# Feed-forward stages of a resident six-stage kernel: units of one tile, or of two tiles with idle matmuls

## The chip, the cores and the metric

One core of a Trainium2 chip runs the whole program. The metric is the device time of one execution in microseconds.

## The reference, cut to what matters

Eight sequences of 512 rows and 128 columns pass through six blocks: mixture of experts, attention with 16 heads, the same mixture again, a gated feed-forward block with quantised operands, attention with one head, and the same feed-forward block again. The feed-forward block is what the change is about:

```python
def fp4_quant_dequant(x):
    xb = x.reshape(shape[:-1] + (shape[-1] // 16, 16))
    scale = jnp.max(jnp.abs(xb), axis=-1, keepdims=True) / 6.0
    scale = jnp.maximum(scale, jnp.float32(1e-12))
    xn = xb / scale
    idx = jnp.searchsorted(_MID, jnp.abs(xn))
    q = _GRID[idx] * jnp.sign(xn) * scale
    return q.reshape(shape)
...
gate = fp4_linear(x, w_gate)
y = fp4_linear(x, w_up)
h = jax.nn.silu(gate) * y
return fp4_linear(h, w_down)
...
x = x + 0.5 * _L1_ffn_ref(_layernorm(x, axis=-1), L1_ffn_w_gate, L1_ffn_w_up, L1_ffn_w_down)
```

## The kernel before, in words

The activations stay in SBUF (`x_res`, 8 batches of 4 tiles of 128 rows); the stages `moe0 attn0 moe1 ffn0 attn1 ffn1` follow one another, each engine running its own program, tied together by semaphores that count up. A stage handles two batches per turn: `steps` (L475) unrolls the first and the last turn and loops over the two between. Weights are quantised once, during the first stage. No planner orders the work; the order on each engine is that of the loop body, written out by hand.

In a feed-forward stage a step `j` is one tile of 128 rows. TensorE (`ffn_tensor`, L1356) multiplies the transposed input by the gate and up weights into banks 0 to 3, transposes the quantised product of tile `j-3` (L1382), at a batch's last tile the next batch's quantised input (L1363, bank 7), and multiplies tile `j-3` by the down weights (L1390). ScalarE (`ffn_scalar`, L1303) evaluates Silu (L1315), copies the transposed results out of PSUM (L1309, L1329), does one step of the quantising chain (L243), and normalises the next batch into `yn` (L368). VectorE (`ffn_vector`, L1194) multiplies the up projection by Silu (L1186), does most of the quantising chain, adds the output to `x` (L1214) and takes the statistics of the next batch (L348, L355). GpSimd (`ffn_gpsimd`, L1269) does the two multiplications of the chain by the inverse scale (L241) and by the scale (L246), and the powers of the statistics (`ln_rstd`, L371).

The chain, `quant_steps` (L225), has ten steps: largest magnitude in each block of 16 (L237), scale (L238), scale nudged up (L239), reciprocal (L240), multiplication (L241, GpSimd), the exponent's leading bits by a mask (L242), an affine step that makes of them the constant to round with (L243, ScalarE), addition and subtraction of it (L244, L245), multiplication by the scale (L246, GpSimd):

```python
lambda: vec.tensor_scalar(exp.bitcast(I32), val.bitcast(I32), 0x40800000, None, ALU.bitwise_and),
lambda: nc.scalar.activation(exp, exp, ACT.Identity, scale=MAGIC / 2, bias=magic[:, :]),
lambda: vec.tensor_tensor(val, val, exp, ALU.add),
lambda: vec.tensor_tensor(val, val, exp, ALU.subtract),
```

It is run for each tile's product (352 wide) and, spread over the first two tiles of a batch, for the next batch's normalised input (512 wide). In the body VectorE interleaves the chain of tile `j` with that of `j-1`, and the statistics stand before a batch's third tile (L1222). GpSimd's order in a step is: statistics' powers, multiplication of tile `j`, of the input, final multiplication of tile `j-1`, of the input (L1282). The last turn of the stage ahead prepares the first batch of a feed-forward stage (`next_stats`, `next_quantise`, L413 to L447), and the feed-forward stage that of the attention behind it (`next_rstd`, `next_norm_vector`).

## Time and profile before

| | us |
|---|---|
| median of 3 runs (lowest, highest) | 1472.49 (1468.18, 1475.03) |
| the profiled execution | 1473.64 |
| its span | 1471.9 |
| first feed-forward stage, 1053.92 to 1208.30 | 154.38 |
| second, 1308.00 to 1462.70 | 154.70 |

A row of a profile names an engine (PE is TensorE, PEld its weight loads, DVE VectorE, ACT ScalarE, POOL GpSimd), the line, the operation and the tiles, `out<-in`. Times are microseconds from the span's start, or nanoseconds where marked. The clock (PEclk) is the share of TensorE's full rate of 2.4 GHz. A stretch runs from one time to another; busy times in it are sums of what lies inside. An instruction's length includes what it waits for once it has begun. All buffers of the feed-forward stages are parts of one tensor and so are called `arena`.

### The profile page before, as it was taken

The numbers are of one execution on the slowest core, as the hardware profiler recorded it, in microseconds if no ns is written. First come the engines' busy times: TensorE is split into PE (matmuls) and PEld (weight loads), VectorE is DVE, ScalarE is ACT, GpSimd is POOL, SyncE is SP. The second block draws the span as 40 slices with busy tenths as digits, with TensorE's granted clock in tenths as the row PEclk, the third lists the DMA queues.
The fourth block names the chain that finished last, engine by engine and source line by source line (L and its number), as shares of the span: only waits on it lengthen the run. The fifth ranks groups of instructions, "written<-read, shape, count | busy, mean of one in ns | idle before, by whom it ended". The sixth has DMA issues, their size and how long they took to land. (4 is left out here: it accounts for less than half of the span.)

```text
span 1471.9 us, 22429 instructions
## 1 busy us (share of the span) xinstructions
PE 1289.4 (88%) x5818; PEld 769.6 (52%) x5818; DVE 977.7 (66%) x3054; ACT 738.8 (50%) x1913; POOL 305.9 (21%) x407
## 2 busy tenths in 40 slices
PE   4999998899999999999999699999867678866675
PEld 4666665454555555555554366666444445644453
DVE  4566665566666666666665366666599976669895
ACT  3444443366676666666667244444444434344442
POOL 1000001111121112112111000000166641126663
PEclk8999999799999999999999899999988989988887
DMA  8222221000000000000000122222000000000002
GB/s 228 72 80 80 78 81 36 1 1 1 1 1 1 2 2 0 1 0 1 1 1 1 44 73 86 79 72 88 23 1 1 1 0 1 1 1 0 1 0 57
DMA packets 32407, 44.11 MB, mean 30 GB/s; under 512 B 3944, under 2 KB 14384, under 8 KB 32304
## 3 DMA queue, kind: packets, MB, share of 16 engines
q1 hardware_dynamic: 32304, 42.97, 9.7%
q8 instruction: 36, 0.59, 0.2%
q14 instruction: 67, 0.55, 0.1%
HBM read 40.60 MB, written 2.36 MB: 29 GB/s over the span
## 5 line engine op out<-in xcount | busy, mean ns | idle before, releaser
L995 DVE CUSTOM_DVE_ANT_0 bank<-bank,mask_kq 128x512 f32<-128x512 f32 (+3 forms) x512 | 238.7, 519 | 189.9 <-PE bank L870 189.9
L1097 ACT ACTIVATE arena<-bank,nmax 128x512 f32<-128x512 f32 (+3 forms) x512 | 264.4, 525 | 158.2 <-DVE nmax L995 154.0
L646 ACT ACTIVATE hbuf<-tbuf 128x512 f32<-128x512 f32 x256 | 161.4, 633 | 251.3 <-DVE tbuf L544 247.7
L544 DVE SCALAR_TENSOR_TENSOR tbuf<-bank,wb 128x512 f32<-128x512 f32 x256 | 175.3, 691 | 160.0 <-PE bank L750 144.5
L757 PE MATMUL bank<-hbuf,downT 128*128 128x512 f32 x512 | 264.1, 599 | 11.5 <-ACT hbuf L646 11.5
L748 PE MATMUL bank<-yT_hi,upT_hi 128*128 128x512 f32 x256 | 184.9, 722 | 0.7 <-DVEq L321 0.7
L870 PE MATMUL bank<-q,k 64*128 64x512 f32 (+3 forms) x1024 | 175.0, 461 | 2.1 <-ACT arena L1097 1.2
L1154 POOL TENSOR_TENSOR vscaled<-arena,rinv 128x512 f32<-128x512 f32 x64 | 66.8, 1044 | 445.4 <-DVE rinv L1000 445.4
L879 PE MATMUL bank<-arena,vscaled 128*64 128x512 f32 (+3 forms) x1024 | 152.0, 439 | 0.0
L870 PEld LDWEIGHTS bank<-q,k 64*128 64x128 f32 x1024 | 89.1, 188 | 85.3 <-issue 37.4
L1390 PE MATMUL bank<-fdT,arena 128*128 128x128 f32 x384 | 70.7, 329 | 66.9 <-ACT arena L1329 66.7
L387 POOL TENSOR_SCALAR rstd_pow<-mv 128x4 f32<-128x4 f32 x48 | 11.2, 234 | 546.3 <-DVE mv L355 544.4
L243 ACT ACTIVATE arena<-arena,magic 128x352 f32<-128x352 f32 (+2 forms) x81 | 50.5, 623 | 137.8 <-DVE arena L242 137.7
L757 PEld LDWEIGHTS bank<-hbuf,downT 128*128 128x128 f32 x512 | 96.9, 190 | 36.8 <-ACT hbuf L646 13.5
L879 PEld LDWEIGHTS bank<-arena,vscaled 128*64 128x64 f32 x1024 | 67.8, 136 | 88.9 <-issue 79.6
L1097 ACT ACTIVATION_READ_ACCUMULATOR arena<-bank,nmax 128x1 f32 x512 | 102.4, 200 | 0.0
L749 PE MATMUL bank<-yT_lo,upT_hi 128*128 128x512 f32 x256 | 102.2, 399 | 0.0
L750 PE MATMUL bank<-yT_hi,upT_lo 128*128 128x512 f32 x256 | 101.6, 397 | 0.0
L1390 PEld LDWEIGHTS bank<-fdT,arena 128*128 128x128 f32 x384 | 56.9, 222 | 83.4 <-ACT arena L1329 74.6
L241 POOL TENSOR_TENSOR arena<-arena,binv 128x352 f32<-128x352 f32 x64 | 62.6, 979 | 106.0 <-DVE binv L240 106.0
L853 PE MATMUL bank<-yT_hi,qkvT_hi 128*128 128x512 f32 x128 | 69.2, 541 | 11.2 <-DVE q L987 11.2
L748 PEld LDWEIGHTS bank<-yT_hi,upT_hi 128*128 128x128 f32 x256 | 49.4, 193 | 52.8 <-issue 46.0
(167 smaller groups left out, 2219.9 us busy)
## 6 DMA issues: line engine op xcount, KB each, us to landing
wb<-w_scratch SPq DMA_DIRECT2D x128, 256.0 KB, 3.1
out_dram<-x_res SPq DMA_DIRECT2D x1, 2048.0 KB, 8.7
arena<-in_L_attn_W_qkv_dram SPq DMA_DIRECT2D x3, 512.0 KB, 8.4
arena<-in_L_ffn_w_down_dram SPq DMA_DIRECT2D x1, 1024.0 KB, 7.1
arena<-in_L_attn_W_o_dram SPq DMA_DIRECT2D x1, 512.0 KB, 6.8
x_res<-in_L_attn_x_dram SPq DMA_DIRECT2D x1, 256.0 KB, 2.7
w_scratch<-wT SPq DMA_DIRECT2D x16, 16.0 KB, 1.4
arena<-in_L_ffn_w_down_dram SPq DMA_DIRECT2D x1, 176.0 KB, 3.3
```

The lines of the kernel that those rows point to most:

```text
L544: nc.vector.scalar_tensor_tensor(tbuf[g % 3][:, :], bank[g % 3][:, :], 0.0, wb[g // CPE % WBR][:, :], ALU.max, ALU.mult).then_inc(s["t"], 1)
L646: nc.scalar.activation(hbuf[g % 3][:, :], tbuf[g % 3][:, :], ACT.Square).then_inc(s["h"], 1)
L748: nc.tensor.matmul(o, upT_hi[:, c, :], yT_hi[n][:, :], start=True, stop=False)
L749: nc.tensor.matmul(o, upT_hi[:, c, :], yT_lo[n][:, :], start=False, stop=False)
L750: nc.tensor.matmul(o, upT_lo[:, c, :], yT_hi[n][:, :], start=False, stop=True).then_inc(s["u"], 1)
L757: nc.tensor.matmul(bank[3 + n % 2][:, :], downT[:, c, :], hbuf[g % G % 3][:, :], start=c == 0, stop=c == CH - 1)\
L853: nc.tensor.matmul(o, qkvT_hi[:, c, ws], yT_hi[n % 2][:, :], start=True, stop=False)
L870: nc.tensor.matmul(bank[(c + h) % 4][:, 0:S - kt * P], k2[g % 2][HALF[h], ks], q2[g % 2][HALF[h], qs], start=True, stop=True).then_inc(s[" ...
L879: last = nc.tensor.matmul(bank[5][h * DH:(h + 1) * DH, kt * P:S], vscaled[g % 2][:, 2 * kt + h, :], prob[g % 2][:, h, ROWS[kt]:ROWS[kt + 1 ...
L995: nc.vector.tensor_tensor_reduce(bank[c % 4][:, 0:w], bank[c % 4][:, 0:w], mask_kq[:, 0:w], -1.0, FAR, ALU.add, ALU.min, nmax[g % 2][:, m: ...
L1097: nc.scalar.activation(prob[g % 2][:, h, ROWS[kt]:ROWS[kt + 1]], bank[c % 4][:, 0:S - kt * P], ACT.Exp, scale=-1.0, bias=nmax[g % 2][:, m: ...
L1390: last = nc.tensor.matmul(bank[5 + j % 2][:, 0:D], f_qT[j % 2][:, c, :], fdT[:, c, :], start=c == 0, stop=c == FT - 1)
```

## The change

A unit of two tiles (`UW = 2`) takes the place of a tile in the feed-forward stages: every elementwise instruction covers 704 elements, with PSUM as one tensor so that an instruction can span two banks; the banks of gate and up are no longer doubled. A batch has two units, so a turn has four. The chain has nine steps: the mask and the affine step give way to an absolute value on ScalarE into bfloat16, and the two fused steps on VectorE take its maximum with the rounding constant themselves. `yn` is doubled, and the input's last step counts on a semaphore of its own (`xf`). The statistics of batch `n+1` and their powers move from the third tile of a batch to the end of its first unit; on GpSimd they stand behind that unit's multiplications. After gate and up, after the transposes, and after down TensorE runs a matmul of the identity by the gate weights into bank 7, which nothing reads. The order of each body is new. The chain of the weights stays.

```diff
 
-        bank = [psum(f"bank{i}", [P, 512]) for i in range(8)]
+        banks = psum("bank", [P, 8, 512])
...
+        def grid_steps(y, val, mag, q, mx, nsc, nud, inv):
...
+            return [
+                lambda: nc.vector.tensor_reduce(mx[:, 0:blocks], yb, AX, ALU.max, apply_absolute_value=True),
+                lambda: nc.vector.tensor_scalar(nsc[:, 0:blocks], mx[:, 0:blocks], -1.0 / 6.0, -1e-12, ALU.mult, ALU.min),
+                lambda: nc.vector.tensor_scalar(nud[:, 0:blocks], mx[:, 0:blocks], NUDGE / 6.0, NUDGE * 1e-12, ALU.mult, ALU.max),
+                lambda: nc.vector.reciprocal(inv[:, 0:blocks], nud[:, 0:blocks]),
+                lambda: nc.gpsimd.tensor_tensor(vb, yb, over(inv), ALU.mult),
+                lambda: nc.scalar.activation(mag, val, ACT.Abs, scale=2.0 ** 22),
+                lambda: nc.vector.scalar_tensor_tensor(val, mag, MAGIC, val, ALU.max, ALU.add),
+                lambda: nc.vector.scalar_tensor_tensor(val, mag, MAGIC, val, ALU.max, ALU.subtract),
+                lambda: nc.gpsimd.tensor_tensor(q_out, q_in, q_over, ALU.mult),
             ]
...
         def ln_norm_scalar(act, s, T, n):
             act.wait_ge(s["rstd"], T.of(1, n + 1))
-            act.wait_ge(s["yT"], T.of(1, n))
+            if n:
+                act.wait_ge(s["yT"], T.of(1, n - 1))
             for t in range(TPB):
-                nc.scalar.activation(yn[:, t, :], x[:, T.tile(n, t), :], ACT.Identity, scale=rstd[:, t:t + 1],
+                nc.scalar.activation(yn_pair[n % 2][:, t, :], x[:, T.tile(n, t), :], ACT.Identity, scale=rstd[:, t:t + 1],
                                      bias=shift[:, t:t + 1]).then_inc(s["yn"], 1)
...
-        JF = 2 * TPB
-        LAG = 3
-        CHAIN = QSTEPS
...
+        UPB = TPB // UW
+        JF = 2 * UPB
+        CHAIN = 9
...
+        def h_steps(u):
+            b = u % 2
+            product = lambda: nc.vector.tensor_tensor(units(f_h[b]), pair(2), units(f_sg[b]), ALU.mult)
+            return [product] + grid_steps(f_h[b], f_v[b], f_a, f_q[b][:, :, 0:F], bmax[b], bscale[b], bnudged[b], binv[b])
+
+        def x_steps(n):
+            y = yn_pair[n % 2][:, :, :].rearrange("p t d -> p (t d)")
+            return grid_steps(y, f_xv, f_xa, f_x, xmax, xscale, xnudged, xinv)
...
+            def product(T, u, first, last):
+                dve.wait_ge(s["sg"], T.at(JF, u + 1))
+                dve.wait_ge(s["u"], T.at(JF, u + 1))
+                if active(u - 2, JF, first, last):
+                    dve.wait_ge(s[f"hc{u % 2}"], chain_at(T, u - 2, CHAIN))
+                h_steps(u)[0]().then_inc(s[f"hc{u % 2}"], 1)
...
+            def h_step(T, u, k, first):
+                dve.wait_ge(s[f"hc{u % 2}"], chain_at(T, u, k))
+                if k == 2 and (u >= 2 or not first):
+                    dve.wait_ge(s["hq"], T.at(JF, u - 1))
+                h_steps(u)[k]().then_inc(s[f"hc{u % 2}"], 1)
...
+            def add_out(T, u):
+                dve.wait_ge(s["o"], T.at(JF, u + 1))
+                xs = x[:, bass.ds(T.tile(0, UW * u), UW), :]
+                nc.vector.scalar_tensor_tensor(xs, bank[6][:, 0:UW * D].rearrange("p (w d) -> p w d", w=UW), 0.5, xs,
+                                               ALU.mult, ALU.add).then_inc(s["acc"], 1)
...
             def body(T, first, last):
...
-                for j in range(JF + LAG + 1 if last else JF):
...
-                    if not last and t == TPB - 2:
-                        ln_stats(dve, s, T, n + 1, F_LINKS)
...
+                for u in range(JF + 3 if last else JF):
+                    n, t = u // UPB + 1, u % UPB
+                    follows = u < JF and not (last and n == 2)
+                    if last and u == UPB + 1:
+                        next_stats(dve, name, s, T, s["acc"], Turn(0, 2, base).of(UPB, 1))
+                    if last and u == UPB + 2:
                         next_norm_vector(dve, name, s, T)
...
                     if follows and t == 0:
                         x_step(T, n, 0)
...
+                        x_step(T, n, 1)
                         x_step(T, n, 2)
...
+                        x_step(T, n, 3)
                     if follows and t == 1:
...
+                        x_step(T, n, 6)
+                    if u < JF:
+                        product(T, u, first, last)
+                    if follows and t == 1:
+                        x_step(T, n, 7)
+                    if u < JF:
+                        h_step(T, u, 1, first)
+                    if active(u - 1, JF, first, last):
+                        h_step(T, u - 1, 7, first)
+                    if u < JF:
+                        h_step(T, u, 2, first)
+                        h_step(T, u, 3, first)
+                        h_step(T, u, 4, first)
+                    if active(u - 1, JF, first, last):
+                        h_step(T, u - 1, 8, first)
+                    if active(u - 3, JF, first, last):
+                        add_out(T, u - 3)
+                    if not last and t == 0:
+                        ln_stats(dve, s, T, n + 1, F_LINKS)
...
+                pool.wait_ge(s["xq"], T.of(XSTEPS - 1, n, k))
+                if k == 8:
+                    pool.wait_ge(s["yT"], T.of(1, n))
+                x_steps(n)[k]().then_inc(s["xf" if k == XSTEPS - 1 else "xq"], 1)
...
             def body(T, first, last):
...
-                    if not last and t == TPB - 2:
-                        ln_rstd(pool, s, T, n + 1, shifted=True)
...
+                for u in range(JF + 1 if last else JF):
+                    n, t = u // UPB + 1, u % UPB
+                    follows = u < JF and not (last and n == 2)
                     if follows and t == 0:
                         x_part(T, n, 4)
...
                     if follows and t == 1:
...
+                        x_part(T, n, 8)
+                    if u < JF:
+                        h_part(T, u, 5, first)
+                    if active(u - 1, JF, first, last):
+                        h_part(T, u - 1, 9, first)
+                    if not last and t == 0:
+                        ln_rstd(pool, s, T, n + 1, shifted=True)
+                    if last and u == UPB + 1:
+                        next_rstd(pool, name, s, T)
...
+                nc.scalar.activation(f_xT[n % 2], bank[0][:, :], ACT.Copy).then_inc(s["xT"], 1)
...
+            def magnitude_h(T, u, first):
+                act.wait_ge(s[f"hc{u % 2}"], chain_at(T, u, X_ACT + 1))
+                if u >= 1 or not first:
+                    act.wait_ge(s[f"hc{(u - 1) % 2}"], chain_at(T, u - 1, CHAIN))
+                h_steps(u)[X_ACT + 1]().then_inc(s[f"hc{u % 2}"], 1)
...
+                for u in range(JF + 2 if last else JF):
+                    n, t = u // UPB + 1, u % UPB
+                    follows = u < JF and not (last and n == 2)
+                    if u < JF:
+                        silu(T, u, first)
+                    if active(u - 1, JF, first, last):
+                        magnitude_h(T, u - 1, first)
+                    if follows and t == 0:
+                        magnitude_x(T, n)
+                    if active(u - 2, JF, first, last):
+                        copy_h(T, u - 2, first)
+                    if not last and t == UPB - 1:
+                        ln_norm_scalar(act, s, T, n + 1)
+                    if follows and t == UPB - 1:
                         copy_x(T, n)
...
+            def transpose_x(T, n, silus):
+                pe.wait_ge(s["xf"], T.of(1, n + 1))
                 pe.wait_ge(s["xT"], T.of(1, n))
+                pe.wait_ge(s["sg"], silus)
                 for t in range(TPB):
-                    last = nc.tensor.transpose(bank[7][:, t * P:(t + 1) * P], f_x[:, t * P:(t + 1) * P], ident[:, :])
+                    last = nc.tensor.transpose(bank[0][:, t * P:(t + 1) * P], f_x[:, t * P:(t + 1) * P], ident[:, :])
                 last.then_inc(s["yT"], 1)
...
+            def gate_up(T, u, first):
+                if u % UPB == 0:
+                    pe.wait_ge(s["xT"], T.of(1, u // UPB, 1))
+                xt = [f_xT[u // UPB][:, (u % UPB * UW + w) * P:(u % UPB * UW + w + 1) * P] for w in range(UW)]
+                if u >= 1 or not first:
+                    pe.wait_ge(s["sg"], T.at(JF, u))
+                for w in range(UW):
+                    last = nc.tensor.matmul(bank[w][:, 0:F], xt[w], fgT[:, :], start=True, stop=True)
+                last.then_inc(s["g"], 1)
+                if u >= 1 or not first:
+                    pe.wait_ge(s[f"hc{(u - 1) % 2}"], chain_at(T, u - 1, 1))
+                for w in range(UW):
+                    last = nc.tensor.matmul(bank[2 + w][:, 0:F], xt[w], fuT[:, :], start=True, stop=True)
+                last.then_inc(s["u"], 1)
...
+            def transpose_h(T, u):
+                pe.wait_ge(s["hq"], T.at(JF, u + 1))
+                pe.wait_ge(s["hTc"], T.at(JF, u))
+                for w in range(UW):
+                    for c in range(FT):
+                        last = nc.tensor.transpose(bank[4 + w][:, c * P:(c + 1) * P], f_q[u % 2][:, w, c * P:(c + 1) * P],
+                                                   ident[:, :])
...
+            def down(T, u):
+                pe.wait_ge(s["hTc"], T.at(JF, u + 1))
+                pe.wait_ge(s["acc"], T.at(JF, u))
+                for w in range(UW):
+                    for c in range(FT):
+                        last = nc.tensor.matmul(bank[6][:, w * D:(w + 1) * D], f_qT[u % 2][:, w, c, :], fdT[:, c, :],
+                                                start=c == 0, stop=c == FT - 1)
                 last.then_inc(s["o"], 1)
 
+            def idle_matmul():
+
+                nc.tensor.matmul(bank[7][:, 0:F], ident[:, :], fgT[:, :], start=True, stop=True)
+
             def body(T, first, last):
-                for j in range(JF + LAG if last else JF):
...
+                for u in range(JF + 3 if last else JF):
+                    n, t = u // UPB + 1, u % UPB
+                    follows = u < JF and not (last and n == 2)
+                    if u < JF:
+                        gate_up(T, u, first)
+                    idle_matmul()
+                    if active(u - 2, JF, first, last):
+                        transpose_h(T, u - 2)
+                    if follows and t == UPB - 1:
+                        transpose_x(T, n, T.at(JF, u + 1))
+                    idle_matmul()
+                    if active(u - 3, JF, first, last):
+                        down(T, u - 3)
+                    idle_matmul()
```

## Rows read from the trace of the kernel before

**Rows 1.** Mean per stretch of the whole stages and of six batches in each; columns as printed.

```profile
core 0: us, PE busy (x) PEld busy (x) DVE busy (x) ACT busy (x) POOL busy (x), PEclk, DMA share, GB/s
1053.92:1208.30 154.38, 104.17 (x448) 68.63 (x448) 133.37 (x407) 65.22 (x140) 86.92 (x108) 0.86 0.00 1
1072.60:1181.16 108.56, 76.39 (x338) 51.07 (x339) 99.42 (x299) 49.59 (x109) 66.72 (x82) 0.89 0.00 1
1308.00:1462.70 154.70, 105.76 (x451) 69.59 (x450) 131.94 (x396) 65.84 (x140) 86.08 (x106) 0.85 0.00 1
1327.34:1436.87 109.53, 77.17 (x338) 51.71 (x339) 99.39 (x299) 50.21 (x109) 67.24 (x83) 0.87 0.00 1
```

**Rows 2.** VectorE's groups by shape, 1072.60 to 1181.16: busy us, mean ns, idle before.

```profile
L242 DVE TENSOR_SCALAR arena<-arena 128x352 int32<-128x352 int32 x24 | 17.1, 714 | 1.4 <-POOL arena L241 1.4
L245 DVE TENSOR_TENSOR arena<-arena 128x352 f32<-128x352 f32 x24 | 14.9, 623 | 0.0
L244 DVE TENSOR_TENSOR arena<-arena 128x352 f32<-128x352 f32 x25 | 13.0, 522 | 0.0
L1186 DVE TENSOR_TENSOR arena<-bank,arena 128x352 f32<-128x352 f32 x24 | 12.6, 524 | 6.6 <-ACT arena L1315 4.0 <-PE bank L1376 0.8
L237 DVE TENSOR_REDUCE bmax<-arena 128x22 f32<-128x352 f32 x24 | 12.1, 506 | 0.0
L240 DVE RECIPROCAL binv<-bnudged 128x22 f32<-128x22 f32 x25 | 7.1, 284 | 0.0
...
L238 DVE TENSOR_SCALAR bscale<-bmax 128x22 f32<-128x22 f32 x24 | 4.2, 174 | 0.0
...
L237 DVE TENSOR_REDUCE xmax<-yn 128x32 f32<-128x512 f32 x6 | 4.0, 673 | 0.0
```

**Rows 3.** Instructions in order of time: start us, length us, engine, line.

```profile
1121.68 1.10 POOL L241 TENSOR_TENSOR arena<-arena,binv 128x352 f32<-128x352 f32 x1 [1.50 <-DVE binv L240]
...
1122.06 1.70 DVE L245 TENSOR_TENSOR arena<-arena 128x352 f32<-128x352 f32 x2
```

**Rows 4.** Order of time: a batch's statistics on VectorE, its powers on GpSimd.

```profile
1123.69 0.86 DVE L348 BATCH_NORM_STATS2 st<-x_res 128x6 f32 x4
...
1125.09 0.18 DVE L355 BATCH_NORM_AGGREGATE mv<-st 128x2 f32<-128x6 f32 x1 [0.33 <-issue]
...
1125.50 0.23 POOL L387 TENSOR_SCALAR rstd_pow<-mv 128x4 f32<-128x4 f32 x1
...
1127.73 0.39 POOL L391 TENSOR_TENSOR shift<-shift,minus_one 128x4 f32<-128x4 f32 x1 [0.18 <-POOL shift L390]
```

**Rows 5.** Line 241 over the whole span: ns least/median/most, first and last start.

```profile
L241 POOL TENSOR_TENSOR arena<-arena,binv x64: 780/937/1150, 1063.4 to 1454.6; 128x352 f32<-128x352 f32 x64
L241 POOL TENSOR_TENSOR arena<-yn,xinv x16: 1051/1054/1062, 1038.9 to 1428.9; 128x512 f32<-128x512 f32 x16
```

**Rows 6.** Order of time on TensorE at full clock (two records make one matmul).

```profile
1122.00 0.74 PEld L1390 LDWEIGHTS bank<-fdT,arena 128*128 128x128 f32 x6 [0.82 <-ACT arena L1329]
...
1122.77 0.76 PE L1373 MATMUL bank<-fgT,f_xT 128*128 128x352 f32 x2
...
1123.37 0.76 PE L1376 MATMUL bank<-fuT,f_xT 128*128 128x352 f32 x2
...
1124.46 0.31 PEld L1382 LDWEIGHTS bank<-ident,arena 128*128 128x128 f32 x3 [0.90 <-POOL arena L246]
```

**Rows 7.** Short stretches with TensorE's granted clock; columns as in rows 1.

```profile
1112.00:1114.00 2.00, 0.00 (x0) 0.00 (x0) 1.28 (x6) 2.00 (x6) 1.02 (x2) 1.00 0.00 0
1114.00:1118.00 4.00, 3.73 (x11) 2.71 (x12) 3.68 (x13) 1.27 (x3) 1.49 (x2) 0.57 0.00 0
1128.00:1132.00 4.00, 3.67 (x12) 2.26 (x10) 3.41 (x10) 2.16 (x6) 2.15 (x4) 0.57 0.00 0
1139.00:1140.00 1.00, 0.27 (x3) 0.03 (x1) 0.96 (x5) 1.00 (x3) 0.00 (x0) 1.00 0.00 0
```

**Rows 8.** Silu's line over the whole span: its table loads.

```profile
L1315 ACT ACT_TABLE_LOAD  x2: 1283/1283/1283, 1059.2 to 1314.2; - x2
```

More of the change, by code:

```diff
@@ L50, in sems @@
             return {n: sem(f"{prefix}_{n}") for n in names.split()}
-        bank = [psum(f"bank{i}", [P, 512]) for i in range(8)]
+        banks = psum("bank", [P, 8, 512])
+        bank = [banks[:, i, :] for i in range(8)]
         x = sb("x_res", [P, NB * TPB, D])
@@ L1332, in body @@
[L1332 to L1348 removed]
+                act.wait_ge(s["u"], T.at(JF, max(0, (n - 1) * UPB)))
@@ new lines, in copy_x, with silu, magnitude_x @@
+                nc.scalar.activation(f_xT[n % 2], bank[0][:, :], ACT.Copy).then_inc(s["xT"], 1)
+            def silu(T, u, first):
+                act.wait_ge(s["g"], T.at(JF, u + 1))
+                if u >= 2 or not first:
+                    act.wait_ge(s[f"hc{u % 2}"], chain_at(T, u - 2, 1))
+                nc.scalar.activation(units(f_sg[u % 2]), pair(0), ACT.Silu).then_inc(s["sg"], 1)
+            def magnitude_x(T, n):
+                act.wait_ge(s["xq"], T.of(XSTEPS - 1, n, X_ACT))
+                x_steps(n)[X_ACT]().then_inc(s["xq"], 1)
@@ L1378, in transpose_h @@
-            def transpose_h(T, j):
-                pe.wait_ge(s["hq"], T.at(JF, j + 1))
-                pe.wait_ge(s["hTc"], T.at(JF, j))
-                for c in range(FT):
-                    last = nc.tensor.transpose(bank[4][:, c * P:(c + 1) * P], f_q[j % 2][:, c * P:(c + 1) * P], ident[:, :])
-                last.then_inc(s["hT"], 1)
-            def down(T, j, first):
-                pe.wait_ge(s["hTc"], T.at(JF, j + 1))
-                if j >= 2 or not first:
-                    pe.wait_ge(s["acc"], T.at(JF, j - 1))
-                for c in range(FT):
-                    last = nc.tensor.matmul(bank[5 + j % 2][:, 0:D], f_qT[j % 2][:, c, :], fdT[:, c, :],
-                                            start=c == 0, stop=c == FT - 1)
+            def gate_up(T, u, first):
[12 more added lines that the diff above has]
+                last.then_inc(s["u"], 1)
```

213 lines of the change are left out of this document (63 added, 150 removed), and 2 rows, old and new, of the table kinds.

## Prediction

> **What bounds the kernel now.** I read the stretches first, since shares over the whole span mix six stages. Each feed-forward stage takes about 154 us, 309 of 1471.9 us together, and between the copy of batch 1 and the copy of batch 7 lie six batches in 108.56 us (first stage) and 109.53 us (second): 18.1 and 18.3, mean 18.17 us a batch [rows 1]. In these stretches VectorE is busy 99.4 of 108.6 us (92%), TensorE 70%, GpSimd 61%, ScalarE 46%, and the granted clock is 0.89 and 0.87. So VectorE bounds these stages, in order behind its chain of quantising steps; what TensorE does is hidden or fills gaps.
>
> Second, the groups by shape [rows 2]. VectorE's time for a tile is a dozen instructions of 0.17 to 0.71 us, each with a fixed part: 352 elements reduce in 506 ns, 512 in 673 ns, so 1.04 ns an element and 140 ns besides. The costliest is the masking step (714 ns a tile), then the subtraction (623 ns), against 522 ns for the addition, which has the same operands. What makes the first two long is GpSimd: two subtractions took 1.70 us together while a GpSimd multiplication begun before them still ran [rows 3]. So part of the 92% is waiting inside instructions.
>
> **The change, part by part.** A unit is two tiles, a batch two units.
>
> VectorE. The masking step goes (24 x 714 ns in six batches, so 2.9 us a batch), and ScalarE's affine step becomes an absolute value. The other steps have half the count at twice the length. A unit of 704 elements: product 0.524 + 352 x 1.04 ns = 0.89, reduce 0.87, two small scalings and the reciprocal 2 x 0.174 + 0.284 = 0.63, two fused steps at the price of the addition [rows 2], 0.522 + 0.37 = 0.89 each, add of 256 elements 0.42: 4.59 us. Per batch the input's quantisation (0.673 + 0.63 + 2 x 0.69 = 2.68) and the statistics (1.58, [rows 4]) come on top: 2 x 4.59 + 4.26 = 13.4 us. A fused step over two SBUF tensors, one of them bfloat16, has no row; I bound it below by the addition without its fixed part of 140 ns (0.75 us) and above by two masking steps (2 x 714 ns = 1.43 us); the addition, with the same two operands, is nearest.
>
> GpSimd. Its multiplication takes 780 ns for 352 and 1051 for 512 elements at the least [rows 5], 1.69 ns an element, so 1.38 us for 704. Per batch 4 x 1.38 + 2 x 1.05 and the statistics' powers, 2.62 us from the first instruction's start to the last one's end [rows 4]: 10.2 us.
>
> ScalarE has 46% busy and as many elements as before; its steps lie beside VectorE's.
>
> TensorE. A 352-wide matmul costs 0.60 us from start to start at full clock, three transposes 0.31, a tile's down matmuls 0.74 [rows 6]. A unit: 4 x 0.60 for gate and up, 0.62, 1.48, and the three idle matmuls 1.80: 6.30 us, a batch with the input's transposes (0.42) 13.0. Before, it was 4 x (1.20 + 0.31 + 0.74) + 0.42 = 9.4 us. TensorE works in order, so what stands behind an idle matmul waits for it.
>
> So the engines alone would allow 13.4 us. What ends last is a loop through three engines. From the product of a batch's first unit: VectorE's product, reduce, the previous unit's addition and the small steps (0.89 + 0.87 + 0.89 + 0.63 = 3.28); GpSimd's multiplication of this unit (1.38), then the final one of the previous unit (1.38), then the next statistics, which stand in GpSimd's queue behind both (2.62), then the last quantising step of the input (1.05), which stands behind the statistics; TensorE's transposes of that input (0.42), on which TensorE waits with nothing to do; behind them an idle matmul, down, an idle matmul, gate and up (0.60 + 1.48 + 0.60 + 1.20 + 1.20 = 5.08), and only then the next batch's product. Sum 15.2, and 0.3 for some ten hand-overs less the overlap of VectorE's durations: 15.5 us a batch. Statistics half a batch ahead take the normalisation off the path but put the powers in front of the input's last step.
>
> Two costs come on top. First, VectorE's subtraction of the previous unit is released together with GpSimd's multiplication. In the rows the subtraction is 0.10 us longer than the addition [rows 2]; I take 0.1, so 15.6. The Trainium skill, SBUF — State Buffer, Who interferes with whom, has it that a VectorE instruction with two SBUF inputs and a GpSimd instruction that reads SBUF exclude each other for the whole instruction; by that the sum would be 16.4. The pair of subtractions that waited in this trace agrees [rows 3]; the mean excess of 0.10 does not go that far.
>
> Second, the clock. TensorE stands idle for some 2.7 us before the input's transposes: the previous unit's transposes end about 7 us after the first product, the input's last step at 3.28 + 2 x 1.38 + 2.62 + 1.05 = 9.7. In the trace TensorE was idle from 1112 to 1114, and the clock was then 0.57 on average from 1114 to 1118, so at half rate (1.2 GHz) for nearly all of it; it fell again about 1128; behind a microsecond at 1139 with 0.27 busy it stayed at 1.00 [rows 7]. A mean of 0.57 over 4 us loses 1.7 us of work, all on the loop. Two thin stretches of three were followed by half rate, but there TensorE was busy 70%, and here it works without a break on both sides of the gap; between nothing and 1.7 I take 0.8, and 16.4 us a batch. No idle matmul lies inside that wait.
>
> Where TensorE has a wait to fill, an idle matmul costs nothing; behind the input's transposes it has none, and two of the three are paid (1.20 of 15.2).
>
> Start and end of a stage: the first batch is filled by a table load and the normalisation, as before. The last unit's chain is longer (7 us grow to about 11), while two tiles fewer stand in front of it: even. At the end of the first stage the attention's statistics on GpSimd now come after the last unit's first multiplication, and VectorE's normalisation waits for them ahead of the last unit's fused steps; up to 3 us. I take 0, with 3 either way. Before and behind the stages one small VectorE step goes: nothing.
>
> Sum: 12 intervals x (18.17 - 16.4) = 21.2 us. The profiled execution took 1473.64 us, 1.2 above the median shown, so 1452 us.
>
> **The rivals.**
> *The engines bound, not the loop* (14.0 us a batch, 1424 us). For it: all three engines sum to no more than 13.4, and the statistics' powers are small, so the steps may slide past one another over several batches. Against it: GpSimd's order in the code fixes the loop.
>
> *No gain* (1473 us). If the exclusion costs a whole fused step, 0.89, and every gap its 1.7, a batch takes 15.5 + 0.89 + 1.7 = 18.1 us. For it: both costs are in the rows. Against: that both come in full in every batch.
>
> *Slower: TensorE at 1.2 GHz on the loop.* From the input's transposes to up lie 5.5 us of TensorE work, the idle matmuls among them; if the clock falls in every wait and stays down until the product is fed, it is 11 us, and 15.6 + 5.5 = 21.1 us a batch, 1473.6 + 12 x 2.93 = 1509 us. It decides from 2.57 us of loss a batch on. For it: the two falls [rows 7]. Against: the rate was back within 4 us, and there is more TensorE work than before on either side of a gap.
>
> *Slower: table loads.* Silu and the absolute value alternate on ScalarE; if they lie in different tables, two loads of 1.283 us [rows 8] a unit, half of them on the loop, give 16.4 + 2.57 = 19.0 us and 1484 us. Against: two such loads are all that Silu has in both stages, though copies and affine steps alternate with it. ScalarE: Activation LUTs, Table sets, in the Trainium skill says that the absolute value, as copy, is in every set; by that this rival costs nothing; no run here shows it yet.
>
> *The idle matmuls don't do what they are put in for:* the clock still falls at the wait for the input, where none of them runs. That is inside the forecast.
>
> **How the numbers follow.** The loop between 15.2 and 17.2 us (1438 to 1462): 0.58. The engines bound: 0.20. No gain: 0.13, of which 0.01 is faster by over 0.5%. TensorE at half rate: 0.06. Table loads: 0.03. A measurement of this kernel can tell about 0.5% (7.4 us). Faster by more: 0.58 + 0.20 + 0.01 = 0.79; within: 0.12; slower: 0.09. The range takes in most of the engines' case (13.6 us a batch gives 1419) and reaches at the upper end to the case without gain (1473).
>
> **What would show it.** The copies of the input should stand 16.4 us apart; VectorE should fall under 85% busy; TensorE should show one wait of 2 to 3 us a batch, for GpSimd's last step of the input, and the first GpSimd instruction before that should follow the statistics without a gap. A 704-wide fused step should take about 0.9 us and a GpSimd multiplication 1.4. Spacing under 14.5 us would mean that the loop slides; a VectorE still over 90% busy that the fused steps cost more, or wait for GpSimd; table loads beside Silu or a clock under 0.8 would show the slower cases.

## The result, and the profile after

The changed kernel takes 1464.58 us (median of 14 runs, 1462.23 to 1469.71) against 1472.46 us for the kernel before on the same chip (14 runs, 1468.18 to 1476.79): a ratio of 0.9947, 95% interval 0.9936 to 0.9957. That is 7.9 us less, where 21 were forecast. The profiled executions' spans are 1462.3 and 1471.9 us, 9.6 apart.

The stretch between the copy of batch 1 and the copy of batch 7 in either stage, the two that answer to [rows 1] (columns as there):

```profile
1068.00:1174.41 106.41, 88.15 (x385) 63.87 (x385) 83.21 (x169) 42.32 (x68) 62.87 (x56) 0.86 0.00 0
1318.60:1424.98 106.38, 87.89 (x385) 63.58 (x385) 82.35 (x168) 42.01 (x69) 62.52 (x56) 0.87 0.00 1
```

A batch takes 212.79 / 12 = 17.73 us; it was 18.17, and 16.4 were forecast. The last interval of each stage (16.87 and 15.55 us) has no powers ahead of the input, as no statistics follow there; the ten others take 18.04 us on average, against 18.34 in the kernel before. VectorE is down from 92% busy to 78%, as forecast; TensorE is up from 70% to 83%, yet its granted clock in these stretches has not risen. So VectorE is no longer the bound, and most of what it lost did not come off the time.

The twelve intervals give 5.3 us of the 9.6 between the spans. By the starts of the copies and of the last additions of both traces the other 4.3 lie outside them: 2.3 ahead of the first copy, 3.1 in the two first intervals, 4.1 between the end of the first stage and the second stage's first copy, less 5.2 behind the last copies (from the last copy to the stage's end 27.1 us became 30.0, and 25.8 became 28.1). Between the stages lies the attention stage, with nearly the same work in both kernels; before and after (columns as above):

```profile
1208.31:1310.30 101.99, 82.68 (x468) 59.48 (x468) 63.05 (x254) 41.79 (x119) 12.67 (x21) 0.94 0.00 1
1204.46:1302.38 97.92, 78.85 (x469) 56.67 (x468) 62.62 (x252) 41.66 (x119) 12.63 (x20) 0.98 0.00 1
```

The granted clock is 0.98 there where it was 0.94, and TensorE's busy time is 3.8 us less. So that part of the gain goes with the clock of a stage that the change is not about; each row is a single trace, and why the clock differs is not shown.

One batch in order of time, first the way from the product of its first unit to the input's transposes, then TensorE's work up to the next product (start, length, engine, line; in brackets the idle time before and what ended it):

```profile
1128.27 0.89 DVE L1229 TENSOR_TENSOR arena<-bank,arena 128x704 f32<-128x704 f32 x1 [0.89 <-PE bank L1422]
1129.19 0.89 DVE L275 TENSOR_REDUCE bmax<-arena 128x44 f32<-128x704 f32 x1
1129.99 0.88 DVE L281 SCALAR_TENSOR_TENSOR arena<-arena 128x704 f32<-128x704 bf16 x1
...
1131.23 0.43 DVE L278 RECIPROCAL binv<-bnudged 128x44 f32<-128x44 f32 x1
1131.57 0.83 DVE L282 SCALAR_TENSOR_TENSOR arena<-arena 128x704 f32<-128x704 bf16 x1
...
1131.73 1.90 POOL L279 TENSOR_TENSOR arena<-arena,binv 128x704 f32<-128x704 f32 x1 [3.22 <-DVE binv L278]
...
1133.60 1.38 POOL L283 TENSOR_TENSOR arena<-arena,bscale 128x704 f32<-128x704 f32 x1
...
1133.82 1.71 DVE L281 SCALAR_TENSOR_TENSOR arena<-arena 128x512 f32<-128x512 bf16 x1
...
1134.95 0.66 POOL L425 TENSOR_SCALAR rstd_pow<-mv 128x4 f32<-128x4 f32 x1
...
1137.39 0.20 POOL L429 TENSOR_TENSOR shift<-shift,minus_one 128x4 f32<-128x4 f32 x1 [0.18 <-POOL shift L428]
1137.58 1.06 POOL L283 TENSOR_TENSOR arena<-arena,xscale 128x512 f32<-128x512 f32 x1
...
1138.76 1.11 PE L1407 MATMUL bank<-ident,arena 128*128 128x128 f32 x4 [2.85 <-POOL arena L283]
...
1139.67 1.38 PE L1445 MATMUL bank<-fgT,ident 128*128 128x352 f32 x2
...
1140.84 1.91 PE L1439 MATMUL bank<-fdT,arena 128*128 128x128 f32 x12
...
1143.18 1.35 PE L1417 MATMUL bank<-fgT,f_xT 128*128 128x352 f32 x4
...
1145.90 0.89 DVE L1229 TENSOR_TENSOR arena<-bank,arena 128x704 f32<-128x704 f32 x1 [1.17 <-PE bank L1422]
```

This is the forecast's loop, step for step: 10.49 us from the product to the input's transposes (9.71 forecast), with no gap on GpSimd but 0.18 us between one power step and the next, then 7.14 us of TensorE to the next product (5.50 forecast). Two things are longer than forecast. GpSimd's first multiplication takes 1.90 us, the second, of the same size, 1.38. And the idle matmul behind the transposes takes 1.38 us for two records where two take 0.76 elsewhere. The clock in that batch, in short stretches (columns as before):

```profile
1136.00:1138.00 2.00, 0.00 (x0) 0.00 (x0) 2.00 (x4) 0.99 (x2) 1.64 (x4) 1.00 0.00 0
1139.00:1140.00 1.00, 1.00 (x5) 1.00 (x5) 0.93 (x4) 0.56 (x3) 0.00 (x0) 0.50 0.00 0
1139.00:1143.00 4.00, 4.00 (x20) 3.40 (x20) 1.93 (x6) 1.07 (x3) 2.76 (x2) 0.66 0.00 0
1143.00:1145.00 2.00, 2.00 (x9) 1.26 (x8) 1.64 (x5) 0.36 (x1) 0.67 (x2) 1.00 0.00 0
```

TensorE does nothing for 2.85 us; behind that the granted clock is 0.50 (1.2 GHz) while it is fully busy, and it is back by 1143. Behind other waits it comes back later. Two batches earlier (between the two instructions a short stretch, columns as before):

```profile
1101.47 1.11 PE L1407 MATMUL bank<-ident,arena 128*128 128x128 f32 x4 [2.85 <-POOL arena L283]
1101.00:1107.00 6.00, 5.53 (x20) 4.78 (x21) 3.07 (x7) 1.78 (x5) 3.59 (x3) 0.50 0.00 0
1110.14 0.89 DVE L1229 TENSOR_TENSOR arena<-bank,arena 128x704 f32<-128x704 f32 x1 [1.83 <-PE bank L1422]
```

Here the transposes, both idle matmuls and down all run at half rate, and the next product comes 8.67 us behind the transposes. Behind the ten waits of 2.36 to 2.86 us in the two stages that way takes 7.09 to 8.67 us, 7.73 on average. The first of the two longer things, GpSimd's multiplication, shows in the groups by shape of the first stretch (busy us, mean ns):

```profile
L279 POOL TENSOR_TENSOR arena<-arena,binv 128x704 f32<-128x704 f32 x12 | 23.0, 1914 | 29.6 <-DVE binv L278 29.6
L283 POOL TENSOR_TENSOR arena<-arena,bscale 128x704 f32<-128x704 f32 x12 | 17.5, 1456 | 0.0
L281 DVE SCALAR_TENSOR_TENSOR arena<-arena 128x704 f32<-128x704 bf16 x12 | 14.2, 1186 | 0.0
L282 DVE SCALAR_TENSOR_TENSOR arena<-arena 128x704 f32<-128x704 bf16 x12 | 10.6, 883 | 0.0
L281 DVE SCALAR_TENSOR_TENSOR arena<-arena 128x512 f32<-128x512 bf16 x6 | 9.2, 1529 | 0.0
```

The fused subtraction, which begins before GpSimd, costs 0.88 us, as forecast; the addition 1.19 on average, as little as the subtraction where GpSimd is idle and 1.73 where it begins behind a GpSimd instruction (1137.65 in that trace). In place of the masking step's and the subtraction's waiting [rows 2, 3] the fused additions wait.

Silu's table loads are as many as before [rows 8]:

```profile
L1356 ACT ACT_TABLE_LOAD  x2: 1283/1283/1283, 1056.9 to 1306.7; - x2
```

### The profile page after: what moved, and what is told of

The parts are those of the page before. It is cut to its first block and busy times, and to the rows that moved or that the text cites. A ratio compares the mean times of both kernels' runs of the same rounds, so it can differ in the third digit from the quotient of the medians.

```text
span 1462.3 us, 22054 instructions
## 1 busy us (share of the span) xinstructions
PE 1325.3 (91%) x6046; PEld 809.2 (55%) x6046; DVE 930.5 (64%) x2718; ACT 722.4 (49%) x1817; POOL 296.9 (20%) x343
## 3 DMA queue, kind: packets, MB, share of 16 engines
HBM read 40.60 MB, written 2.36 MB: 29 GB/s over the span
## 5 line engine op out<-in xcount | busy, mean ns | idle before, releaser
L425 POOL TENSOR_SCALAR rstd_pow<-mv 128x4 f32<-128x4 f32 x48 | 16.2, 337 | 542.4 <-DVE mv L392 540.5
L1445 PE MATMUL bank<-fgT,ident 128*128 128x352 f32 x228 | 95.1, 514 | 0.0
L279 POOL TENSOR_TENSOR arena<-arena,binv 128x704 f32<-128x704 f32 x32 | 60.1, 1879 | 81.6 <-DVE binv L278 81.6
L787 PEld LDWEIGHTS bank<-yT_lo,upT_hi 128*128 128x128 f32 x256 | 49.4, 193 | 46.5 <-issue 46.2
L1356 ACT ACTIVATE arena<-bank 128x704 f32<-128x704 f32 x32 | 24.2, 757 | 100.3 <-PE bank L1417 100.3
```

The costliest lines, as they stand in the source:

```text
L279: lambda: nc.gpsimd.tensor_tensor(vb, yb, over(inv), ALU.mult),
L787: nc.tensor.matmul(o, upT_hi[:, c, :], yT_lo[n][:, :], start=False, stop=False)
L1445: nc.tensor.matmul(bank[7][:, 0:F], ident[:, :], fgT[:, :], start=True, stop=True)
```

## The experiments

The theory after the result: the loop is right, and its two added costs were taken too small: the exclusion, by which GpSimd's multiplication and VectorE's subtraction hold each other up (1.90 - 1.38 = 0.52 us), and the half rate behind the wait (taken as 1.7 in the texts below). The rivals: the idle matmuls cost nothing where they stand; the length of a unit makes the time; GpSimd's powers are what the wait is for; VectorE is still on the path. Every experiment is the changed kernel with the edit shown, cut to what matters. "A batch" is a sixth of the stretch from the second to the last copy of the input. Ratios are to the kernel before, run on the same chip.

### No idle matmuls (e1_no_idle)

```
         gate_up(T, u, first)
-    idle_matmul()
...
-    idle_matmul()
...
-    idle_matmul()
```

> The changed kernel without its three idle matmuls a unit. Theory (a loop of 17.7 us a batch: product, GpSimd's three long steps with the statistics' powers between them, the input's transposes, down, gate and up; TensorE idle 2.8 us in it and at half rate behind that): two idle matmuls (1.2 us) leave the loop and the fall of the clock stays as it is (1.7 us), so 16.6 us a batch, 12 x 1.1 = 14 us less than the 1464.6 us of the changed kernel: about 1451. Rival (the idle matmuls hold the clock, and without them all of the input's transposes, down, gate and up run at 1.2 GHz): 10.5 + 2 x 4.4 = 19.3 us a batch, about 1483.

Measured: 1457.76 us, 0.9896 (0.9870 to 0.9922), faster than the change. The first stage's stretch:

```profile
1070.92:1171.65 100.73, 68.21 (x314) 52.45 (x315) 83.87 (x171) 42.65 (x69) 62.92 (x56) 0.79 0.00 0
```

A batch is 16.79 us, 16.71 in the second stage: 1.0 less than with them, though the clock is 0.79 on average. So the idle matmuls cost about a microsecond a batch where the change puts them, with what they do for the clock (0.86 with them) already counted; the forecast charged two of three to the loop (1.20). They do not keep the clock from falling at the wait. A batch is close to the 16.6 expected; the time is less so (1451), and the difference lies outside the twelve intervals (12 x 1.0 us less there, 6.1 us less between the spans of 1462.3 and 1456.2). From the last copy of the first stage to the first of the second it is 132.6 us in this trace and 128.0 in the changed kernel's, at a clock of 0.91 and 0.97.

### All idle matmuls in the wait (e2_idle_in_wait)

```
-    idle_matmul()
     if active(u - 2, JF, first, last):
         transpose_h(T, u - 2)
+    idle_matmul()
+    idle_matmul()
+    idle_matmul()
     if follows and t == UPB - 1:
         transpose_x(T, n, T.at(JF, u + 1))
-    idle_matmul()
...
-    idle_matmul()
```

> The same three idle matmuls a unit, all of them between the unit's transposes and the input's transposes, where TensorE waits 2.8 us. Theory: they fill 1.8 us of the wait, the clock does not fall (1.7 us), and none stands behind the input's transposes any more (1.2 us): 14.9 us a batch, 12 x 2.8 = 34 us less: about 1431, clock over 0.95 in the six batches. Rival (TensorE's amount of work bounds, or VectorE and GpSimd at their shared port do): no change within 4 us of 1464.6.

Measured: 1441.19 us, 0.9795 (0.9779 to 0.9812).

```profile
1065.73:1158.99 93.26, 78.88 (x386) 54.94 (x387) 88.32 (x175) 42.03 (x68) 62.99 (x56) 0.98 0.00 1
```

The same matmuls in the same number, 1.2 us a batch less than with none, and the clock is 0.98. At 15.54 us a batch it falls short of the 14.9 expected: VectorE is 95% busy here, its waits inside instructions counted, and in mid-stage the product behind the transposes no longer waits for TensorE, so VectorE is probably the bound again.

### Only the wait filled (e11_fill_only)

```
     if active(u - 2, JF, first, last):
         transpose_h(T, u - 2)
+    if follows and t == UPB - 1:
+        for _ in range(3):
+            idle_matmul()
     if follows and t == UPB - 1:
         transpose_x(T, n, T.at(JF, u + 1))
```

> The change with three more matmuls of the identity just ahead of the input's transposes, in the wait of 2.8 us; nothing is moved and nothing taken out. They take about 1.8 us of a wait in which TensorE does nothing. Theory (of the 17.73 us a batch 1.7 are the half rate behind that wait): the granted clock over six batches rises from 0.86 to over 0.95, a batch takes about 16.0 us, and the time is 1464.6 - 12 x 1.7 = 1444 us, although TensorE is given more work. Rival (the clock is not what costs, the queue of powers and input on GpSimd is): the wait ends when it did, the batch stays at 17.5 to 17.8 us, and the time is 1461 us or more whatever the clock does.

Measured: 1447.82 us, 0.9837 (0.9806 to 0.9868).

```profile
1067.81:1164.74 96.93, 88.35 (x421) 61.82 (x420) 87.15 (x175) 42.08 (x69) 62.98 (x56) 0.98 0.00 1
1310.87:1408.75 97.88, 89.06 (x421) 62.15 (x421) 85.98 (x171) 41.98 (x69) 62.58 (x56) 0.98 0.00 1
```

A batch is 16.23 us, 1.50 under the change, with nothing moved and TensorE given more to do. One wait, and the next product:

```profile
1132.52 0.65 PE L1407 MATMUL bank<-ident,arena 128*128 128x128 f32 x4 [1.08 <-POOL arena L283]
1138.26 0.89 DVE L1229 TENSOR_TENSOR arena<-bank,arena 128x704 f32<-128x704 f32 x1 [0.38 <-PE bank L1422]
```

In mid-stage TensorE still waits 1.1 us for the input, and the clock does not fall behind that. The input comes as late as before (10.5 us behind the product), but from the transposes to the next product it is 5.74 us instead of the change's 7.73. So the half rate is shown as a cause, at 1.5 us a batch; 12 x 1.5 = 18 us, and the time went down by 17. In mid-stage the copies stand about 16.25 us apart against 18.04, so there it is 1.8. The rival falls.

### A short subtraction beside GpSimd's multiplication (e12_short_subtract, e13_fill_short_subtract)

Most of a unit's subtraction is left out here; its length falls from 0.83 to 0.11 us. The second kernel has the three matmuls of the last experiment too.

```
+    sub = BLK if len(q.shape) == 3 else width
...
-    lambda: nc.vector.scalar_tensor_tensor(val, mag, MAGIC, val, ALU.max, ALU.subtract),
+    lambda: nc.vector.scalar_tensor_tensor(val[:, 0:sub], mag[:, 0:sub], MAGIC, val[:, 0:sub], ALU.max, ALU.subtract),
```

> The change, with the second fused step (the subtraction) of a unit cut to its first 16 of 704 elements, so that most of a unit's subtraction is left out and its result means nothing; the order, the waits and the input's chain stay. VectorE's instruction that runs beside GpSimd's multiplication falls from 0.83 to about 0.2 us. Theory (the 0.53 us by which that multiplication is longer lies on the loop): line 279 on 704 elements falls from 1.90 to about 1.4 to 1.5 us, a batch takes 0.4 to 0.5 us less, and the time is 1464.6 - 12 x 0.45 = 1459 us, within 3. Rival A (VectorE's own time is on the path after all): 2 x 0.65 us a batch, 1449 us or less. Rival B (the exclusion only moves: the input's fused step now begins beside the first multiplication and takes the turn ahead of GpSimd's final one, which grows from 1.38 to about 1.9): 1464 us, within 3.

> The same cut subtraction in the version with three more matmuls in the wait for the input (1447.8 us, 16.2 us a batch, clock 0.98), where the clock cannot hide or add anything. Most of a unit's subtraction is left out. Theory: 0.4 to 0.5 us a batch less, 15.8 us, and 1447.8 - 12 x 0.45 = 1442 us, within 3. Rival A (VectorE on the path): 1433 us or less. Rival B (the exclusion moves to GpSimd's final multiplication): 1448 us, within 3.

Measured: 1452.89 us, 0.9878 (0.9863 to 0.9893), and 1440.84 us, 0.9790 (0.9775 to 0.9804). The multiplication's line in the first (numbered 280 there; ns least/median/most):

```profile
L280 POOL TENSOR_TENSOR arena<-arena,binv x32: 1383/1385/1388, 1061.5 to 1428.7; 128x704 f32<-128x704 f32 x32
```

The second kernel's stretches in the two stages:

```profile
1074.43:1167.90 93.47, 86.92 (x421) 61.61 (x421) 76.98 (x170) 42.46 (x68) 56.52 (x56) 0.99 0.00 1
1310.73:1403.01 92.28, 85.79 (x421) 61.15 (x420) 76.40 (x169) 42.40 (x68) 56.52 (x56) 1.00 0.00 1
```

The multiplication is back at 1.385 us, so it was the subtraction that it waited for. GpSimd's final multiplication stays at a median of 1.386 us (1.380 in the changed kernel), so Rival B, by which the exclusion only moves, falls. At full clock (e13 against e11) the short subtraction is worth 7.0 us, 0.58 a batch, which the theory's 1442 (within 3) holds; in mid-stage the copies stand 15.7 us apart against 16.25, and from the product to the input's transposes it is 9.98 us instead of 10.50. VectorE loses about 1.4 us a batch (2 x 0.72) and the time follows by less than half of it, so Rival A falls. By the stretches a batch is 15.48 us, 0.75 under the kernel without the cut; a single interval of 17.60 us in that one's second stage is part of the difference. With the clock left to fall, the gain (11.7 us) was larger than the theory's 5.4: the clock is higher there too (0.91 in the first stretch against 0.86), so this kernel does not price the exclusion by itself, and the other does.

### The subtraction ahead of the small steps (e4_subtract_first)

```
         h_step(T, u - 1, 7, first)
+    if active(u - 1, JF, first, last):
+        h_step(T, u - 1, 8, first)
     if u < JF:
         h_step(T, u, 2, first)
         h_step(T, u, 3, first)
         h_step(T, u, 4, first)
-    if active(u - 1, JF, first, last):
-        h_step(T, u - 1, 8, first)
```

> VectorE's subtraction of the previous unit goes ahead of the small scalings, so that it no longer runs beside GpSimd's first multiplication. Theory (the two exclude each other, and that is the 0.53 us that the multiplication took over its undisturbed 1.38): the multiplication falls from a median of 1.90 to 1.38 us, but the subtraction now stands in front of it (0.83 us): the time stays within 4 us of 1464.6, rather up. Rival (704-wide multiplications with this shape simply take 1.9 us): the multiplication stays at 1.9 and the time rises by 12 x 0.8 = 10 us to 1475.

Measured: 1485.25 us, 1.0098 (1.0081 to 1.0115), some 21 us worse than the change. Line 279 (ns least/median/most):

```profile
L279 POOL TENSOR_TENSOR arena<-arena,binv x32: 1383/1384/1387, 1062.3 to 1459.8; 128x704 f32<-128x704 f32 x32
```

The multiplication does fall to 1.38 us, but neither price was right. The 0.83 us stands on the loop in full; in the first stage GpSimd's next multiplication now meets the input's fused step (1.88 us at 1140.05 in that trace), the wait for the input grows to 3.3 us, and the clock over six batches falls to 0.83. So the step put ahead of the small steps is paid three times there; what each of the three costs was not taken apart.

### The input's transposes behind down (e5_tx_late, e6_tx_late_no_idle)

```
         transpose_h(T, u - 2)
-    if follows and t == UPB - 1:
-        transpose_x(T, n, T.at(JF, u + 1))
     idle_matmul()
     if active(u - 3, JF, first, last):
         down(T, u - 3)
     idle_matmul()
+    if follows and t == UPB - 1:
+        transpose_x(T, n, T.at(JF, u + 1))
```

The second is the same without the three idle matmuls.

> TensorE's order is changed: the input's transposes come last in a unit, after down and the third idle matmul. Theory: what stood behind the wait (idle, down, idle: 2.7 us) fills it, the clock does not fall, and from the transposes to gate there is only ScalarE's copy (0.7 us): 14.3 us a batch, 12 x 3.4 = 41 us less: about 1424. Rival (the port or the amount of TensorE's work bounds): no change within 4 us of 1464.6.

> The input's transposes last in a unit, and no idle matmul at all. With the transposes last and the idle matmuls kept the kernel took 1439.8 us and a batch 15.55. Theory (that kernel is bound by VectorE and GpSimd shutting each other out, TensorE has time to spare, and what hurt the changed kernel was one wait and its place, not a want of activity): 1440 within 6 us. Rival (the idle matmuls are what holds the clock): the clock of the six batches falls below 0.85 and the time is over 1455.

Measured: 1439.79 us, 0.9789 (0.9769 to 0.9808), and 1445.90 us (1440 to 1450), 0.9812 (0.9772 to 0.9852). The stretch of the first:

```profile
1069.83:1164.21 94.38, 82.25 (x396) 56.55 (x396) 90.20 (x173) 42.52 (x68) 63.51 (x57) 0.97 0.00 1
```

One line of it, a small scaling of the input's chain (ns least/median/most):

```profile
L277 DVE TENSOR_SCALAR xnudged<-xmax x16: 180/1308/1311, 1037.8 to 1389.6; 128x32 f32<-128x32 f32 x16
```

The stretch of the second:

```profile
1065.89:1164.13 98.24, 71.62 (x324) 52.30 (x324) 90.81 (x173) 42.70 (x68) 63.89 (x57) 0.84 0.00 0
```

Down now runs in the wait. A batch is 15.73 us, not the 14.3 of the sum: VectorE is 96% busy, 1.1 us of it a small scaling of 32 elements that stands still while GpSimd works (1.31 us against 0.18). Without the idle matmuls the clock falls to 0.84, as the rival had it, and yet the time is only 3 to 6 us worse (by the ratios and by the medians), at the edge of what the theory allowed: with TensorE off the loop, a slow TensorE costs little here.

### The small scalings behind the product (e8_late_small_behind)

The version above, with the input's steps 1 to 3 moved behind the product of the unit.

```
         x_step(T, n, 0)
-        x_step(T, n, 1)
-        x_step(T, n, 2)
-        x_step(T, n, 3)
...
         product(T, u, first, last)
+    if follows and t == 0:
+        x_step(T, n, 1)
+        x_step(T, n, 2)
+        x_step(T, n, 3)
```

> The input's transposes last, and VectorE's small scalings and reciprocal of the input behind the product instead of ahead of it. Theory (port): in the kernel of 1439.8 us a small scaling of 32 elements took 1.31 instead of 0.18 us, since it waited for GpSimd's final multiplication with the next product queued behind it; behind the product it takes 0.2, the product starts 1.1 us earlier and the rest of the chain 0.6 later: 0.5 us a batch, 12 x 0.5 = 6 us less: about 1434. Rival (TensorE's up matmuls set the product's start): no change within 3 us of 1439.8.

Measured: 1444.82 us, 0.9812 (0.9782 to 0.9842). The same line of this kernel:

```profile
L277 DVE TENSOR_SCALAR xnudged<-xmax x16: 181/182/182, 1036.2 to 1393.5; 128x32 f32<-128x32 f32 x16
```

That wait is gone. The product behind it and the next fused addition, in order of time:

```profile
1120.96 0.89 DVE L1229 TENSOR_TENSOR arena<-bank,arena 128x704 f32<-128x704 f32 x1 [1.19 <-PE bank L1423]
...
1123.21 1.22 DVE L281 SCALAR_TENSOR_TENSOR arena<-arena 128x704 f32<-128x704 bf16 x1
```

The product comes only 0.8 us earlier, since it now waits 1.19 us for the up matmuls, as the rival had it. Behind it stand the small steps, and the fused addition takes 1.22 us instead of 0.88, as the input's multiplication on GpSimd now begins ahead of it. In mid-stage a batch stays at 15.6 us; nothing was won.

### GpSimd's powers behind the input's last step (e7_powers_behind, e10_late_behind)

On GpSimd the powers go from the end of a batch's first unit to behind the input's last multiplication, on ScalarE the copy of the input goes ahead of the normalisation. The second kernel has the late transposes too.

```
     if follows and t == 1:
         x_part(T, n, 8)
+    if not last and t == 1:
+        ln_rstd(pool, s, T, n + 1, shifted=True)
...
-    if not last and t == 0:
-        ln_rstd(pool, s, T, n + 1, shifted=True)
```

> The changed kernel with one part undone: on GpSimd the powers of the next statistics come behind the input's last multiplication instead of ahead of it (and ScalarE's copy of the input ahead of the normalisation that waits for the powers). The prediction held the powers to be 2.62 us of the loop; if so, 12 x 2.6 = 31 us less, 1433 us. Theory now: VectorE's two fused steps of the input end only 0.65 us before the powers do, as the first waits out a GpSimd multiplication (1.71 instead of 0.68 us), so 12 x 0.65 = 8 us less: about 1457.

> The input's transposes behind down, as in the version of 1439.8 us, and GpSimd's powers behind the input's last multiplication, with the copy of the input ahead of the normalisation on ScalarE. Theory (with the transposes late, TensorE waits for the input no more, and VectorE with its waits for GpSimd is the bound, 96% busy): moving the powers gives nothing more, 15.5 to 15.8 us a batch and 1440 us, within 6. Rival (the powers are still on the path): 0.65 us a batch less, 15.0 and 1432 us or less.

Measured: 1452.59 us, 0.9854 (0.9814 to 0.9894), and 1443.86 us, 0.9808 (0.9782 to 0.9834). The stretch of the first:

```profile
1073.13:1170.90 97.77, 83.00 (x385) 59.56 (x385) 79.62 (x169) 44.02 (x72) 62.06 (x59) 0.92 0.00 1
```

The second, in order of time, one of the steps that wait for the normalisation:

```profile
1118.91 0.69 DVE L275 TENSOR_REDUCE xmax<-yn 128x32 f32<-128x512 f32 x1 [2.19 <-ACT yn L406]
```

Of the powers' 2.62 us a batch, 31 us in twelve, 12 us come off. In mid-stage the way from the product to the input's transposes is 10.0 us instead of 10.5, where 0.65 less was expected. Part of the gain is the clock (0.92): in each stage one wait is 0.2 to 0.4 us, and behind the next, of 2.37 us, the rate stays up, while it falls behind three more of the same length. With the transposes late there is nothing left to win in the time, as expected, though a batch is 16.0 us and not 15.5 to 15.8, and not for the reason expected: VectorE is 84% busy there and waits 2.2 us a batch for a normalisation that comes late. Moving the powers back gives that wait in place of the one that it takes away.

### Units of one tile, no idle matmuls (e9_units_of_one)

```
-        UW = 2
+        UW = 1
...
-    idle_matmul()
...
```

> The changed kernel with units of one tile, so the new chain and the new order but twice the instructions, and without idle matmuls. To be set beside the run without idle matmuls (1457.8 us, units of two). Theory (the units save VectorE its fixed parts: per batch 4 x 2.93 + 4.26 = 16.0 us of work instead of 13.4, and with some 2 us of waiting for GpSimd 18): 1468, within 8. Rival (the new chain and order are the whole gain and the length of the unit does nothing): 1458 or below.

Measured: 1469.37 us (1459.5 to 1473.5), 0.9945 (0.9920 to 0.9969). Against 0.9896 with units of two and no idle matmuls, two tiles a unit are worth about 7 us, with some 5 either way, and the rival falls. The nine steps and the early statistics with units of one are some 8 us faster than the kernel before.

## Why the prediction was off in size

- **The bound of before and the new loop** were right: the steps, their order, and the wait at its end are in the trace as the sum has them. With both added costs out of the way (e13) a batch takes 15.5 us over the twelve intervals and 15.7 in mid-stage; the forecast's loop is 15.5.
- **The exclusion** is the first step that failed: "I take 0.1". The mean excess of the subtraction [rows 2] was read as the price, but there the two engines met as it came, and GpSimd's side of it stood in another row: its multiplication of 352 took from 780 to 1150 ns [rows 5]. Here the reciprocal releases both at once in every batch, VectorE begins 0.16 us ahead, and GpSimd pays 0.52; taking it away gave 0.58 us a batch by the time and 0.53 in mid-stage (e13). The Trainium skill, SBUF — State Buffer, SBUF: two separate sides, says that of a VectorE instruction with two SBUF inputs and a GpSimd instruction that reads SBUF the one that starts first holds the shared ports for its whole instruction, and the other stands still. An estimate by that rule is that the multiplication grows by what is left of the subtraction when it begins, 1131.57 + 0.83 - 1131.73 = 0.67 us; the trace has 0.52. The prediction's sum by that rule (0.89 on the loop) was too high, since the whole step was counted and not what was left of it.
- **The clock** is the second, and the larger: "between nothing and 1.7 I take 0.8". It fell behind the wait in nearly every batch, for 1.5 us a batch over the twelve intervals and 1.8 in mid-stage (e11), where the forecast's most was 1.7. The argument that TensorE works without a break on both sides of the gap was wrong: what the engine did before and behind the 2.85 us did not keep the rate. The two falls of the trace [rows 7] were the row to go by, in full. Together, in mid-stage: 15.7 + 0.5 + 1.8 = 18.0, which is what the ten intervals take; the forecast had 15.5 + 0.1 + 0.8. It took all twelve for alike, and the last of each stage, without the powers, brings the mean down to 17.73.
- **The idle matmuls**: right on both counts. They cost 1.0 us a batch (1.2 forecast), and none of them was in the wait.
- **The rivals.** "No gain" named the mechanism that came, at 18.1 us a batch, and its size in mid-stage; it was given 0.13. Its exclusion was too high (0.89) and the spans still differ by 9.6 us: 3.0 in the ten intervals, 2.3 in the two last ones, 4.3 outside the twelve. The rival at half rate on the whole loop did not come: the rate was back before gate and up had run, and the way from the transposes to the product took at most 8.67 us, not 11. Table loads did not come: there are two, as before. The Trainium skill, ScalarE: Activation LUTs, Table sets, has the absolute value in every set; the trace agrees with its two loads.
- **Start and end of a stage**, taken at 0 within 3: each stage's end is 2.3 to 2.9 us longer, as the sum feared for one of them, and the starts and the stretch between the stages are 9.5 us shorter together. So 4.3 of the 9.6 us between the spans come from places where the forecast had put nothing, and the 4.1 between the stages, at the higher clock there, are luck as far as the forecast goes.
- **Signs named in advance**: VectorE under 85% and the wait of 2 to 3 us came; copies 16.4 us apart and a multiplication of 1.4 us did not, and these two point to the two steps.

## What to carry to other kernels

When the bound moves from one engine to a loop through several, price the loop's waits as they fall in every turn, not by an average over instructions that met by chance. Work that only keeps TensorE's clock up belongs inside the wait and ahead of the late input: the same three matmuls a unit, moved into it, gave some 23 us (e2). And look first for real work that can stand in the wait, here down: it needs one statement moved, and 1439.8 us (0.9789) beats both kernels.

## What was not expected

A VectorE scaling of 32 elements, with one input, took 1.31 us in place of 0.18 where GpSimd was already running: the exclusion is not only for steps with two inputs. The trace of before had it already: the masking step, with one input too, takes 0.33 us at 1125.81 there and 0.91 at 1110.42, where it begins behind a GpSimd multiplication. A TensorE wait of 1.1 us left the clock at 0.98 on average (e11), while one of 2.85 us in the same place was followed by 1.2 GHz in nearly every batch. And the attention stage between the two, which the change is not about, took 4 us less in the trace in which its clock was 0.98 than in the one in which it was 0.94.
